# Delta rule: the decay of the state as eight scaled copies on ScalarE in place of one product on GpSimd

## The diff under test

`state_decay` moves from GpSimd's program to ScalarE's. GpSimd made it ahead of `first_inverse`, as one product with the decays broadcast over the columns. ScalarE makes it behind `weights` in both chunks of a block, as eight activations of 128 x 64, each with one column of `g_last` as its scale for each partition. The wait for `late_rhs` (which counts the chunks whose `g_last` is written) is added; the semaphore `s_mul`, for which `new_state` waits, is raised by the last of the eight.

```diff
@@ GpSimd
-                def state_decay(u, c):
-                    pool.wait_ge(s["s_sb"], u + START)
-                    pool.wait_ge(s["y_ps"], u + START)
-                    nc.gpsimd.tensor_tensor(S[:, 1 - c], S[:, c], g_last[:, 1 - c].unsqueeze(2).broadcast_to([P, HP, CH]), ALU.mult).then_inc(s["s_mul"], 1)
...
-                        state_decay(u, 0)
                         first_inverse(u)
                         square_inverse(u)
...
                         squares_q(n + 1, 1 - p, u)
-                        state_decay(u, 1)
                         first_inverse(u)
@@ ScalarE
+                def state_decay(u, c):
+                    act.wait_ge(s["late_rhs"], u + START)
+                    act.wait_ge(s["s_sb"], u + START)
+                    act.wait_ge(s["y_ps"], u + START)
+                    for hp in range(HP):
+                        last = nc.scalar.activation(S[:, 1 - c, hp], S[:, c, hp], ACT.Copy, scale=g_last[:, 1 - c, hp:hp + 1])
+                    last.then_inc(s["s_mul"], 1)
...
                         powers(u)
                         weights(u)
+                        state_decay(u, 0)
                         values(n, p, 0)
                         second(u)
...
                         gates(n, p)
                         powers(u)
                         weights(u)
+                        state_decay(u, 1)
                         nc.scalar.preload_act_table(ACT.Sqrt)
                         norms(m)
                         x_std(m + 1)
```

## The computation

```python
alpha = sigmoid(h @ alpha_w + alpha_b)      # a decay for each row of each head's state
beta = sigmoid(h @ beta_w + beta_b)

def step(s, inp):                           # s: heads x 64 x 64
    qt, kt, vt, at, bt = inp
    s = s * at[..., None]
    u = einsum('bhd,bhdv->bhv', kt, s)
    s = s + bt[..., None, None] * (kt[..., None] * (vt - u)[..., None, :])
    out = einsum('bhdv,bhd->bhv', s, qt)
    return (s, out)
```

## Where the time went without the edit

| What | before |
|---|---|
| median of 3 runs | 4791.67 us (4786.15 to 4791.99) |
| profiled execution's own time | 4790.4 us |
| its span | 4788.6 us |
| busy over the span: TensorE, VectorE, ScalarE, GpSimd | 84%, 49%, 40%, 30% |
| stretch of the delta rule | 1900 to 4070 us, 2170 us |
| busy there: TensorE, VectorE, ScalarE, GpSimd | 1986.60, 1455.23, 1316.34, 1313.56 us |
| granted TensorE clock there | 0.98 |

### Profiler output for the unedited kernel

The page is one execution under the profiler, slowest core; times in us unless marked ns, Lnnn a source line. Parts: engine busy times, 40 slices in busy tenths (PEclk is TensorE's granted clock), DMA queues, the critical chain, the costliest instruction groups (busy, mean ns, idle before and its releaser), DMA issues. The chain is left out here.

```text
span 4788.6 us, 148745 instructions
## 1 busy us (share of the span) xinstructions
PE 4030.1 (84%) x66016; PEld 2688.9 (56%) x66017; DVE 2354.1 (49%) x3437; ACT 1907.8 (40%) x2815; POOL 1427.9 (30%) x1335
## 2 busy tenths in 40 slices
PE   8788798887698874999989998999989998788855
PEld 4333243332444543888878887888878887333322
DVE  4333343333311134666766666666766666233344
ACT  2222222222111112665666655665666665111122
POOL 0000000000210022665656565666656565000000
PEclk9998899888699997999999999999999999898988
DMA  3000000000401122000000000000000000100000
GB/s 117 3 0 0 0 16 3 0 0 0 188 15 32 36 68 85 7 11 10 10 9 9 10 10 11 7 10 10 11 8 10 10 11 9 54 18 26 5 16 26
DMA packets 76426, 105.53 MB, mean 22 GB/s; under 512 B 7424, under 2 KB 58432, under 8 KB 73536
## 3 DMA queue, kind: packets, MB, share of 16 engines
q1 hardware_dynamic: 65600, 74.07, 4.5%
q10 hardware_dynamic: 7168, 14.17, 0.8%
q0 software_dynamic: 3072, 8.39, 0.5%
HBM read 68.69 MB, written 27.92 MB: 20 GB/s over the span
## 5 line engine op out<-in xcount | busy, mean ns | idle before, releaser
L586 POOL MEMSET c_zeros<- 128x256 f32 x1 | 0.3, 313 | 1207.2 <-POOLq L51 1207.2
L1478 DVE TENSOR_TENSOR d_rhs_lv<-d_qk,d_ex 128x256 f32<-128x256 f32 x386 | 265.7, 740 | 0.0
L2068 PE MATMUL f_bank<-f_y,f_w 128*128 128x512 f32 x512 | 228.3, 607 | 6.7 <-DVE f_y L2104 6.4
L1705 PE MATMUL d_f<-d_rows,d_pick 64*128 64x128 f32 x1584 | 123.5, 297 | 76.8 <-DVE d_qk L1453 51.2
L1133 POOL TENSOR_TENSOR d_lhs_diag<-d_kb,d_ex 128x512 f32<-128x512 f32 x65 | 147.5, 2269 | 103.4 <-ACT d_exs L1270 98.7
L2068 PEld LDWEIGHTS f_bank<-f_y,f_w 128*128 128x128 f32 x512 | 100.6, 197 | 138.0 <-issue 127.8
L407 PE MATMUL l_bank<-y,w 128*128 128x512 f32 x256 | 129.7, 670 | 51.7 <-DVE y L449 51.7
L129 ACT ACTIVATE l_norm_square<-l_norm_centre 128x1024 f32<-128x1024 f32 x24 | 25.4, 1057 | 358.2 <-DVE l_norm_centre L142 358.2
L1507 DVE COPY_PREDICATED d_UQ<-d_level_masks,d_Z 128x256 f32<-128x256 uint32 x256 | 99.2, 437 | 138.8 <-issue 115.7
L1705 PEld LDWEIGHTS d_f<-d_rows,d_pick 64*128 64x128 f32 x1584 | 104.7, 199 | 92.2 <-issue 74.9
L1150 POOL TENSOR_TENSOR d_MMi<-d_MM,d_masks 128x512 f32<-128x512 f32 x64 | 81.8, 1277 | 239.1 <-ACT d_MM L1274 239.1
(11 more groups left out here) (359 smaller groups left out, 10671.7 us busy)
## 6 DMA issues: line engine op xcount, KB each, us to landing
sorted_in<-c_zeros SPq DMA_DIRECT2D x1, 5248.0 KB, 27.1
c_r_in<-sorted_in SPq DMA_DIRECT2D x40, 128.0 KB, 2.0
sorted_out<-c_r_y ACTq DMA_DIRECT2D x40, 128.0 KB, 1.7
c_gate<-in_expert_gate SPq DMA_DIRECT2D x9, 512.0 KB, 13.7
c_up<-in_expert_up SPq DMA_DIRECT2D x9, 512.0 KB, 14.5
c_down<-in_expert_down SPq DMA_DIRECT2D x9, 512.0 KB, 15.1
f_mid<-mid SPq DMA_DIRECT2D x9, 512.0 KB, 4.0
d_xb<-x SPq DMA_DIRECT2D x34, 128.0 KB, 2.8
```

The lines of the kernel that those rows point to most:

```text
L1478: last = nc.vector.tensor_tensor(rhs_lv[:, l, :, j].rearrange("p h (m t) -> p h m t", t=half), blocks(qk2[p][:, c, :, j], half)[:, :, :, 1 ...
L1705: mm = nc.tensor.matmul(ps[:, P * hp:P * hp + P], pick[HALF[y], G4 * y + hp], rows[HALF[y], j], start=True, stop=True)
L2068: mm = nc.tensor.matmul(dst[m % 2][:], w[:, k, P * m:P * m + P], y2[:, k], start=(k == 0), stop=(k == KD - 1))
```

## On the chip

Run time went up by 1.6%.

The changed kernel takes 4869.30 us (median of 4 runs, 4863.64 to 4873.71) against 4791.83 us before (4 runs): 77.5 us more, a ratio of 1.0162 with a 95% interval of 1.0144 to 1.0179. The forecast was 4825 us, between 4795 and 4860 us. The profiled execution took 4863.64 us by its own time, and its span is 4861.8 us.

The account below looks back on a forecast made before the run. TensorE, busy 1986.60 of 2170 us, was taken to bound the kernel where the change acts. 32 blocks x 1.1 = 35 us on 4791.67 gave 4827 us; likeliest 4825, 8 times in 10 between 4795 and 4860 us.

Parts of the forecast that it names:

- the product taken from GpSimd would give nothing back: GpSimd, each chunk: dropping its 1.04 us product gains nothing, as GpSimd then still waits 1.65 us for ScalarE's N2 copy (second chunk).
- the copies are free in the first chunk of a block: ScalarE, first chunk: the eight copies fall where it already waits, 2.5 us in each of 53 cases, so no cost.
- The price of the copies, 1.8 us for eight: ScalarE: a copy of 64 columns was estimated at 0.22 us, about 1.8 us for eight.
- 1.1 us of it would reach VectorE: Second chunk, copies ahead of the norms' square roots: 1.8 us less the 0.7 us before VectorE took the norms up.
- TensorE would then start 1.1 us later: Second chunk: TensorE, already waiting 0.41 us for VectorE's reciprocal before spreading the norms, starts that 1.1 us later.
- nothing would absorb a delay: Scans, scaled keys and the inverse's third step follow on the same two engines, so the 1.1 us stays in each block.

## Afterwards

### Why the prediction was wrong

The loss of 77.5 us comes from the second chunk of each of the 32 blocks. The eight copies that decay the state stand ahead of the square roots of the key and query norms on ScalarE. The norms reach VectorE later, just after GpSimd has begun its long product (kqG, 2.36 us; the shorter kH, 1.28 us, goes ahead of it), and VectorE's add of 1e-6 to them is held until that product ends: it takes 2.21 us where it took 0.68.

The table is read from the timelines of all blocks: means over the blocks, in us. All columns but the last two are the second chunk's, counted from its first mask product, which is the product with a triangular mask with which VectorE begins the chunk. The scans are the two running sums of the decays that VectorE makes behind the new state. "To the next block" is the distance from that mask product to the first one of the next block, which is all that is left of the block.

| kernel | add starts | add takes | new state starts | first scan takes | scans end | to the next block | median time |
|---|---|---|---|---|---|---|---|
| before | 8.43 | 0.68 | 10.81 | 2.01 | 14.47 | 35.26 | 4791.8 |
| copies in the first chunk only | 8.48 | 0.71 | 10.90 | 1.94 | 14.49 | 35.36 | 4790.6 |
| copies behind the norms | 8.56 | 0.76 | 11.03 | 1.87 | 14.55 | 35.22 | 4794.5 |
| four ahead, four behind | 9.18 | 0.85 | 11.73 | 1.21 | 14.61 | 35.09 | 4788.0 |
| all ahead, add on ScalarE | - | - | 12.33 | 1.21 | 15.20 | 35.76 | 4812.3 |
| all ahead, kqG first | 10.16 | 0.99 | 12.85 | 1.21 | 15.72 | 36.27 | 4826.2 |
| as changed | 10.13 | 2.21 | 14.05 | 1.21 | 16.92 | 37.71 | 4869.3 |

The block grows by 37.71 - 35.26 = 2.45 us, and 32 x 2.45 = 78 us, which is about the measured loss. Point by point:

- That the product taken from GpSimd would give nothing back: right. With the copies placed behind the norms the product is gone too, and the kernel takes 4794.5 us. In the changed kernel GpSimd starts kH 8.62 us behind the mask product, as it did before (8.59).
- That the copies are free in the first chunk of a block: right. There alone they gave 4790.6 us.
- The price of the copies, 1.8 us for eight: they take 2.03 us, 0.24 us from one to the next. That is small beside what follows. The Trainium skill, "ScalarE: Activation LUTs", section "What ACT_TABLE_LOAD costs", gives 186 ns plus 0.833 ns for each element, 93 ns more for a scale read per partition, and an overlap of 93 ns back to back. By it a copy lasts 332 ns and eight take some 2.0 us (an estimate from that page); the trace agrees, with 334 to 389 ns for one.
- That 1.1 us of it would reach VectorE, as the norms lay ready for 0.7 us before: too little. The one chunk from which this was read had its add at 8.87 us behind the mask product; in 19 of the 32 it stood between 8.1 and 8.3, right behind the square root, and over the blocks its start moved by 1.70 us.
- That TensorE would then start 1.1 us later: this is the step that failed. It took the add and the reciprocal to last as long as before. The reciprocal does (1.75 us in every kernel), the add went from 0.68 to 2.21 us. So the new state starts 3.24 us later, 1.70 for the start and 1.53 for the add. The sign of it stood in the row of the add in that chunk: over 256 columns it took 1.13 us there and ended 0.16 us behind GpSimd's product kH, while the shortest of all blocks took 0.28.
- That nothing would absorb a delay: wrong as well, and the other way. With four copies ahead and four behind, the new state starts 0.92 us later than before and the block is no longer. What absorbs it is the first scan, which in the kernel before was itself held by kqG. In 24 of the 32 blocks it began while kqG ran, and took 2.27 us; in the other 8 it began behind kqG, and took 1.21. In the changed kernel it always takes 1.21. So 0.8 of the 3.24 us come back, the scans end 2.45 us later, and the block grows by the same 2.45. The delay of 1.1 us that was forecast would by itself have cost next to nothing, as the 0.92 us did. That the kernel came out slower, as forecast, is in this respect luck: the loss comes from the held add, which was not counted.

The view is the timeline of VectorE and GpSimd in such a block before the change; the two scans together take 3.39 us there, against 2.33 us in the chunks where they begin behind kqG:

```profile
2218.52 2.35 POOL L1167 TENSOR_TENSOR d_kqG<-d_qk,d_exs 128x1024 f32<-128x1024 f32 x1
...
2219.68 3.39 DVE L1441 TENSOR_TENSOR_SCAN d_n<-d_carry_on,d_n 128x512 f32<-128x512 f32 x2
```

What holds the add was tested from both sides. Taken off VectorE, with all eight copies still ahead of the norms, the kernel took 4812.3 us: 57 of the 77.5 us are gone with the held add. Some 21 us stay, from the later norms and from an add that takes 0.51 us on ScalarE. Left on VectorE, with GpSimd making kqG ahead of kH, the add took 0.99 us at the same start, and the kernel 4826.2 us. So it is GpSimd's running product that holds it, for as long as that one still runs, and the two changes of placement exclude ScalarE's load as such.

The Trainium skill, "SBUF — State Buffer", section "Who interferes with whom", names a mechanism for the add: VectorE's second pair of ways into SBUF is GpSimd's only one, a `tensor_scalar` on VectorE can enter a two-port mode that needs it, and whoever issues first keeps it for the whole instruction, while "the other fully blocks (not throttle)". The traces agree: in all blocks of the kernels that have the add on VectorE it ends shortly behind the end of a GpSimd product (0.15 us in nearly all, 0.23 at most), whether it takes 0.28 us or, started 0.3 us into a product of 2.36 us, 2.21 us. No run here shows the ports themselves.

One part stays open. From the kernel with kqG first to the changed one, the new state and the end of the scans move by 1.20 us, but the block by 1.44 us. In the changed kernel, behind TensorE's wait of 2.46 us for the reciprocal, its granted clock falls to half, the level of 1.2 GHz, for about 3 us. The view is the busy time in stretches (the granted clock is the third figure from the end), first of the changed kernel, then of the one with kqG first, where TensorE had waited 1.23 us:

```profile
3076.00:3078.00 2.00, 1.89 (x40) 1.70 (x44) 2.00 (x3) 0.00 (x0) 0.00 (x0) 0.74 0.00 0
3078.00:3080.00 2.00, 2.00 (x84) 2.00 (x76) 2.00 (x4) 0.59 (x1) 1.17 (x3) 0.50 0.03 8
3080.00:3083.00 3.00, 3.00 (x60) 2.52 (x55) 2.90 (x7) 2.06 (x3) 3.00 (x6) 0.94 0.00 0
```

```profile
3053.60:3055.60 2.00, 1.80 (x101) 1.54 (x98) 2.00 (x3) 0.58 (x1) 0.20 (x1) 1.00 0.03 8
```

The lower clock stands in all blocks. From 14 to 22 us behind the mask product the granted clock of the changed kernel is 0.74 on the mean and below 0.8 in all 32 blocks; with kqG first it is 0.95 and below 1 in 9 of them, before the change 0.94 and below 1 in 10. The spread with which TensorE goes on once VectorE has scaled the keys then starts 0.50 us behind them, where with kqG first it starts 0.19 us behind them. The 0.24 us per block, 8 us in all, are most likely that; no run changes the clock alone, so it is not shown.

### What to carry to other kernels

Work added to an engine with idle time is free only if nothing that another engine waits for stands behind it. The same eight copies in the second chunk cost 77 us ahead of the norms and nothing behind them, so ask what stands next in that engine's order before asking how busy it is. And when an operation on VectorE will start later, look at what GpSimd is doing at the new time: a row in the trace whose durations scatter (283 to 1275 ns for one shape) is already being held in many places, and a small shift can put it behind a longer product. The same look tells what a delay is worth: where VectorE's next operation was being held anyway, here the scan, the first microsecond was free. And one chunk is not enough to read: the one behind the forecast had an add of 1.13 us and a new state at 11.70 us, where 24 of 32 had the new state at about 10.5 us.

### What the runs showed of the hardware

- A simple add on VectorE, SBUF to SBUF over 256 float32 columns, waits for the GpSimd product that is running: 2.21 us when it starts 0.3 us into a product of 2.36 us, 0.28 us at the shortest, when the product was about to end. A running sum over 512 columns on VectorE waits too: 2.27 us in the middle of that product, 1.21 us behind it. VectorE's reciprocal of the same tile takes 1.752 to 1.755 us in every kernel, in the middle of that product or not.
- The wait is for the running product only. With two GpSimd products back to back, the waiting add came in between: it ended at 3050.74, while kqG had run to 3050.59 and kH to 3051.86.
- Eight ScalarE copies of 128 x 64 with a scale per partition follow each other at 0.24 us, 2.03 us in all, where one GpSimd product over the same 128 x 512 took 1.04 us.
